# Layer 0's inverse over w on two row halves at once, and two evictions turned so that neighbours in SBUF come first

## The chip, the cores and the metric

The kernel runs on the 8 NeuronCores of one Trainium2 chip. Each core holds all images of the input for layer 0's forward transform and eight own images of depth for everything behind it. The metric is the device time of the slowest core, in microseconds (us). Before the change three runs took 815.94, 816.47 and 819.14 us; the median is 816.47 us.

## The reference, cut to what matters

Four layers, each `x = x + layer(group_norm(x))`, on an input of 64 x 64 x 64 positions with 32 channels. The change touches the end of layer 0 and the end of layer 2.

```python
# layer 0: a spectral convolution; X is the 3-D real FFT of the normalised input, padded to 127 in each direction
out_ft = out_ft.at[:m1, :m2, :m3, :].set(oc1)      # four corners of 16 x 16 x 16 modes, oc2 to oc4 likewise
...
y = jnp.fft.irfftn(out_ft, s=(fft_d, fft_h, fft_w), axes=(0, 1, 2), norm='ortho')
return y[:d, :h, :w, :]
# the four layers
x = x + _L0_conv_ref(_gn(x), L0_conv_w1r, ...)     # x1 in the kernel's words
x = x + _L1_conv_ref(_gn(x), L1_conv_grid, L1_conv_W)   # x2: a spline for each channel
x = x + _L2_conv_ref(_gn(x), L2_conv_W, L2_conv_b)      # x3: a 3 x 3 convolution of signs
x = x + _L3_conv_ref(_gn(x), L3_conv_W)                 # a 2-D spectral convolution
```

Only few modes are kept, so each transform is a matrix product with a small table of cosines and sines. Layer 0's inverse goes over depth, then over h, then over w; the last two are what changes.

## The kernel before, in words

A core works through its phases: layer 0's forward transform of all images, its products with the weights, the inverse over depth, and, from 543 us on, `phase_images`, where the core's eight images go in four pairs `i` = 0 to 3 through the rest of layer 0, layer 1 and layer 2, and where the end of layer 3 stands. A pair is two images; `d2` is the image of the pair.

Inside `phase_images` each engine has its own list of instructions, written out by hand, and they meet in semaphores. For a pair `i` the steps are:

- `back0(i)` (TensorE, L1891): layer 0's inverse over h. The stationary operand is a slice of `IM` (the spectrum of a pair, 64 rows for each image), the moving one the table `gh`. It fills two PSUM banks `PB`, one for each image, and `rows_back` (ScalarE, L1566) copies them to `AI`.
- `back0_w(i, blocks)` (TensorE, L1906): the inverse over w, four blocks of 512 columns; the stationary operand is a slice of `AI`, the moving one the table `gw`. The blocks go through three PSUM banks `PA` in turn, which `conv` and `turn_back` use too; `block_free` waits until the bank's last reader is done.
- `add_x1(i, blocks)` (VectorE, L1678): adds a block of PSUM to `X`, the core's own input, in place. That is x1. A row of `X` holds 64 positions of w times 32 channels.
- `turn(i, blocks)` (TensorE, L1920) transposes x1, `turned` (ScalarE, L1577) copies it to `XT`; `normalise`, `deviations`, `variance1` and `scale_in` (VectorE) and one power on GpSimd make layer 1's group norm; SyncE and GpSimd issue the DMAs (L1352) that copy it four times.
- Layer 1's spline takes 12 tiles `n` for each pair: `clamp` (VectorE, L1755), `square` (ScalarE, L1610, 2 us each), and `add_u` and `add_f` (TensorE, L2010 and L2021). `add_spline` (VectorE, L1768 and L1773) adds the sums after every third tile.
- `signs`, `turn_back` (L1999) and `conv` (L1959) are layer 2; `after_conv(i, blocks)` (ScalarE, L1602) copies its four blocks from `PA` to `X3`, which is ordered by channel first and w second. `forward3` (TensorE, L1974) begins layer 3 on `X3`, and `back_stats` (VectorE, L106) its group norm.

The loop over `i` does layer 1 of pair `i`, the rest of layer 2 and the beginning of layer 3 of pair `i - 1`, and layer 0's end of pair `i + 2`. Pairs 0 and 1 go through layer 0's end ahead of the loop. At the end come `mix3` (L2045), `over_h3` (L2069) and `over_w3` (L2085): layer 3's products and inverse. `over_w3` works on row halves already: 64 rows, 128 stationary columns, 128 moving ones, two halves in turn.

## Time and profile before

| | us |
|---|---|
| median of 3 runs | 816.47 |
| the profiled execution | 815.27 |
| its span on the slowest core (core 0) | 813.5 |
| TensorE busy | 625.4 (77%) |
| VectorE busy | 531.8 (65%) |
| ScalarE busy | 285.9 (35%) |

```profile
span 813.5 us, 20445 instructions; the slowest of 8 cores (802.8 to 813.5 us)
## 2 busy tenths in 40 slices
PE   8899989879963656567665577547999989998686
DVE  3888887667872456656745655737989898774025
ACT  3555555531310110111101111002977758653121
PEclk9999999998995877887878877689999999999779
```

A slice is 20.3 us. `phase_images` begins in slice 27 (from 0). PE is TensorE, PEld its loading of stationary operands, DVE VectorE, ACT ScalarE, POOL GpSimd. A matmul of float32 stands as two records in the trace, and so does its loading.

### The profile page before, as it was taken

How to read it: one execution, taken by the hardware profiler on the slowest of the kernel's cores; microseconds unless marked ns; L12 is line 12 of the kernel's file. 1: busy time of each engine (PE TensorE's matmuls, PEld its weight loads, DVE VectorE, ACT ScalarE, POOL GpSimd, SP SyncE). 2: the span in 40 equal slices, each digit the busy share in tenths (PEclk: the TensorE clock that was granted, in tenths of full speed). 3: DMA queues.
4: the chain of work that ended last, by engine and by line, in shares of the span. 5: the costliest groups of instructions: out<-in, count | busy, mean ns of one | idle time of the engine just before them, and what ended most of it. 6: DMA issues, size and time to landing. Idle time of an engine off the chain costs nothing.

```text
span 813.5 us, 20445 instructions; the slowest of 8 cores (802.8 to 813.5 us)
## 1 busy us (share of the span) xinstructions
PE 625.4 (77%) x8655; PEld 415.2 (51%) x8655; DVE 531.8 (65%) x1081; ACT 285.9 (35%) x478; POOL 284.6 (35%) x320
## 2 busy tenths in 40 slices
PE   8899989879963656567665577547999989998686
PEld 5777777856541333344342344235445544447675
DVE  3888887667872456656745655737989898774025
ACT  3555555531310110111101111002977758653121
POOL 5998896576999500000000000002633214110000
PEclk9999999998995877887878877689999999999779
DMA  8999999599998999999999999934493517450455
GB/s 258 338 337 332 332 337 310 190 326 340 305 334 268 322 346 328 346 340 345 344 340 348 320 348 341 350 110 143 135 246 75 147 34 202 150 156 21 134 141 223
DMA packets 48870, 210.29 MB, mean 259 GB/s; under 512 B 16488, under 2 KB 29384, under 8 KB 35340
## 3 DMA queue, kind: packets, MB, share of 16 engines
q1 hardware_dynamic: 41094, 200.03, 74.6%
q0 software_dynamic: 2496, 6.18, 2.8%
q10 hardware_dynamic: 5190, 2.78, 1.2%
q8 instruction: 69, 1.13, 0.5%
q14 instruction: 21, 0.17, 0.1%
HBM read 183.29 MB, written 9.44 MB: 237 GB/s over the span
## 4 chain that ended last, share of the span: by engine, by line
DMA 30%; PE 29%; DVE 7%; ACT 4%; issue 4%; SPq 4%; POOL 2%; ACTq 1%; DVEq 0%; POOLq 0%
DMA L_w<-in_L_conv_w 27%; PE B_pm L943 7%; PE C_pu L2010 3%; PE C_pf L2021 3%; PE L_pd L325 3%; SPq L780 3%; DMA O_four<-in_L_conv_w 2%; ACT C_square L1610 2%; PE C_pa L2085 2%; POOL C_copies L1352 2%; PE C_pb L1974 1%; DVE C_wk L1755 1%; PE C_pb L2045 1%; PE C_pa L1906 1%; PE C_pa L2045 1%
## 5 line engine op out<-in xcount | busy, mean ns | idle before, releaser
L846 DVE TENSOR_TENSOR B_cross<-B_pm,L_diag 128x1024 f32<-128x1024 f32 x63 | 77.1, 1224 | 118.2 <-PE B_pm L943 116.6
L727 POOL DMA_DIRECT2D K_im<-K_y_last x2 | 1.4, 678 | 263.7 <-ACT K_y_last L810 263.7
L943 PE MATMUL B_pm<-L_w,B_sz 128*32 128x256 f32 x640 | 54.4, 498 | 38.2 <-DMA L_w<-in_L_conv_w 36.4
L851 DVE TENSOR_REDUCE B_r<-B_cross 128x128 f32<-128x1024 f32 x63 | 76.9, 1220 | 2.2
L616 PE MATMUL A_ph<-A_fh,L_once 128*64 128x68 f32 x1664 | 64.7, 225 | 9.4 <-issue 7.4
L943 PE MATMUL B_pm<-L_w,L_shared 128*32 128x256 f32 x576 | 46.8, 482 | 31.7 <-DMA L_w<-in_L_conv_w 31.7
L1610 ACT ACTIVATE C_square<-C_wk,K_shut 128x2048 f32<-128x2048 f32 x32 | 63.2, 1994 | 19.5 <-DVE C_wk L1755 14.5
L616 PEld LDWEIGHTS A_ph<-A_fh,L_once 128*64 128x64 f32 x1664 | 58.8, 137 | 18.6 <-issue 8.7
L810 ACT ACTIVATE L_shared<-L_pd 32x256 f32<-32x256 f32 x64 | 23.9, 374 | 111.6 <-PE L_pd L325 104.7
L436 ACT ACTIVATE L_shared<-A_ph 128x340 f32<-128x340 f32 (+1 forms) x96 | 46.4, 483 | 41.8 <-PE A_ph L616 27.3
L810 ACT ACTIVATE B_sz<-L_pd 32x256 f32<-32x256 f32 x64 | 23.9, 374 | 105.2 <-PE L_pd L325 103.9
L325 PEld LDWEIGHTS L_pd<-L_fd,L_modes 64*128 64x128 f32 x480 | 53.9, 309 | 9.7 <-issue 9.7
L325 PE MATMUL L_pd<-L_fd,L_modes 64*128 64x128 f32 x480 | 56.7, 391 | 0.0
L943 PEld LDWEIGHTS B_pm<-L_w,B_sz 128*32 128x32 f32 x640 | 24.8, 137 | 62.1 <-DMA L_w<-in_L_conv_w 28.1
L2010 PE MATMUL C_pu<-C_square,K_cb 128*32 128x512 f32 x384 | 50.9, 604 | 2.0 <-ACT C_square L1610 1.5
L943 PE MATMUL B_pm<-O_four,L_shared 128*32 128x256 f32 x416 | 31.8, 462 | 25.3 <-DMA O_four<-in_L_conv_w 23.1
L943 PE MATMUL B_pm<-O_four,B_sz 128*32 128x256 f32 x352 | 28.4, 479 | 27.5 <-DMA O_four<-in_L_conv_w 24.9
L943 PEld LDWEIGHTS B_pm<-L_w,L_shared 128*32 128x32 f32 x576 | 22.0, 133 | 52.0 <-DMA L_w<-in_L_conv_w 23.3
L2021 PE MATMUL C_pf<-C_square,K_ca 128*32 128x512 f32 x384 | 47.1, 593 | 0.3 <-DVE C_xt L1773 0.2
L499 POOL COPY L_once<-L_once 128x768 f32<-128x768 f32 (+2 forms) x36 | 42.8, 1242 | 10.1 <-DMA L_once<-in_x 10.1
L1755 DVE TENSOR_SCALAR C_wk<-C_copies,K_low,K_high 128x2048 f32<-128x2048 f32 x32 | 43.8, 1386 | 0.3 <-ACT C_square L1610 0.3
L742 POOL TENSOR_TENSOR L_modes<-L_modes,L_part 128x256 f32<-128x256 f32 x60 | 43.0, 739 | 2.4
(242 smaller groups left out, 1266.1 us busy)
## 6 DMA issues: line engine op xcount, KB each, us to landing
L_w<-in_L_conv_w SPq DMA_DIRECT2D x34, 2048.0 KB, 27.3
O_four<-in_L_conv_w SPq DMA_DIRECT2D x22, 2048.0 KB, 26.9
L_once<-in_x SPq DMA_DIRECT2D x12, 1024.0 KB, 17.0
O_four<-in_x SPq DMA_DIRECT2D x10, 1024.0 KB, 17.5
L_w<-in_x SPq DMA_DIRECT2D x10, 1024.0 KB, 17.7
L_w<-in_L_conv_w SPq DMA_DIRECT2D x12, 512.0 KB, 17.8
C_copies<-C_xt SPq DMA_DIRECT2D x40, 128.0 KB, 4.0
O_four<-in_L_conv_w SPq DMA_DIRECT2D x8, 512.0 KB, 13.7
```

The lines of the kernel that those rows point to most:

```text
L325: ins = pe.matmul(self.pd[:, kg * 128:kg * 128 + 128], by_depth[rows, 4 * quad:4 * quad + 4, :, :, :, kw, ri] .rearrange("p j a c g -> p ( ...
L436: return act.activation(dst, src, ACT.Copy)
L616: ins = pe.matmul(P_h[b][c2 * 64:c2 * 64 + 64, at], XN[n % 2][:, 2 * g + c2], fh[:, :], start=True, stop=True, tile_position=(0, c2 * 64))
L742: pool.tensor_tensor(ours, ours, scratch.rearrange("p (n g) r -> p n g r", g=8), ALU.subtract).then_inc(s_centred, 1)
L810: return act.activation(dst, src, ACT.Copy)
L846: dve.tensor_tensor(cross[:], P_m[u % 2][:, :].rearrange("p (n b) -> p n b", b=8), l0.diag[:].unsqueeze(1).broadcast_to([128, 128, 8]), AL ...
L851: dve.tensor_reduce(R[t % 2][:, 2 * half:2 * half + 2].rearrange("p k s o -> p (k s o)"), cross[:], AX_X, ALU.add).then_inc(s_r, 1)
L943: ins = pe.matmul(P_m[u % 2][kg * 32:kg * 32 + 32, at:at + 256], SZ[kw % 2][:, 2 * half + k2, hh * 4 + kg, 2 * s:2 * s + 2] .rearrange("p ...
L1610: act.activation(QK[n % 4], WK[n % 3], ACT.Square, bias=shut[:, n % KG:n % KG + 1]).then_inc(s_q, 1)
L1755: dve.tensor_scalar(WK[n % 3].rearrange("q (w f) -> q w f", w=4), TT[:, :, b * 512:b * 512 + 512], low[:, g:g + 1], high[:, g:g + 1], ALU. ...
L2010: ins = pe.matmul(PU[w4 * C:w4 * C + C, :], CB[:, g], QK[n % 4][:, w4 * 512:w4 * 512 + 512], start=(g == 0), stop=(g == KG - 1), tile_posi ...
L2021: ins = pe.matmul(PF[w4 * C:w4 * C + C, :], CA[:, g], QK[n % 4][:, w4 * 512:w4 * 512 + 512], start=(g == 0), stop=(g == KG - 1), tile_posi ...
```

## The change

There are four edits.

- **The inverse over h in 32 columns.** each matmul of `back0` has 32 stationary columns (every 16th of `IM`) where it had 64 (every 8th), so a pair takes 64 matmuls and not 32. Each half of the partitions (64 rows) of `AI` now holds both the real and the imaginary parts, 32 rows each, for half of the channels; before, one half held the real and the other the imaginary parts of all.
- **The inverse over w on row halves.** `back0_w` takes 64 rows and 128 moving columns for each matmul, alternately from the lower and the upper half, into two different banks: 16 matmuls for a pair where there were 8 of 128 rows and 256 columns. The two blocks of a pair of blocks end together, so both banks must be free first. The table `gw` has 128 columns, not 256. Where the blocks were issued in pieces of 2, 1 and 1 at tiles 5, 6 and 7, they are issued as 2 and 2 at tiles 5 and 7; for pair 1, ahead of the loop, as 2 and 2 around `spread_first`, not 3 and 1.
- **x1's additions.** `add_x1` walks `X` in runs of four neighbouring channels (4 elements of 4 bytes) and reads PSUM with a step of 128 elements; before, it walked PSUM in order and `X` with a step of 8 elements.
- **Layer 2's eviction.** `after_conv` writes `X3` in runs of 16 neighbours and reads PSUM with a step of 32 elements; before, it read PSUM in order and wrote `X3` with a step of 64 elements.

```diff
-        self.gh, self.gw = pl.sb("gh", [128, 128]), pl.sb("gw", [128, 256])
+        self.gh, self.gw = pl.sb("gh", [128, 128]), pl.sb("gw", [128, 128])
...
-                    act.activation(X3[i][:].rearrange("q (c w) -> q w c", w=W)[:, 16 * b:16 * b + 16],
-                                   block_bank("x3", i, b)[:, :].rearrange("q (w c) -> q w c", c=C), ACT.Copy).then_inc(s_x3, 1)
+                    act.activation(X3[i][:].rearrange("q (c w) -> q w c", w=W)[:, :, 16 * b:16 * b + 16],
+                                   block_bank("x3", i, b)[:, :].rearrange("q (w c) -> q c w", c=C), ACT.Copy).then_inc(s_x3, 1)
...
-                xg = X[i % 2].rearrange("q (w o g) -> q g w o", o=4, g=8)
+                xg = X[i % 2].rearrange("q (w j c) -> q w j c", j=2, c=16)
                 for b in blocks:
                     dve.wait_ge(s_y, 4 * i + b + 1)
-                    part = xg[:, 2 * b:2 * b + 2]
-                    dve.tensor_tensor(part, block_bank("x1", i, b)[:, :].rearrange("q (g w o) -> q g w o", g=2, o=4), part,
+                    part = xg[:, :, :, 4 * b:4 * b + 4]
+                    dve.tensor_tensor(part, block_bank("x1", i, b)[:, :].rearrange("q (n j w) -> q w j n", n=4, j=2), part,
                                       ALU.add).then_inc(s_x1, 1)
...
-                for g in range(8):
-                    for ri in range(2):
-                        for d2 in range(PAIR):
-                            rows = slice(d2 * 64, d2 * 64 + 64)
-                            ins = pe.matmul(PB[d2][ri * 64:ri * 64 + 64, g * 64:g * 64 + 64], IM[i % 2][rows, g::8],
-                                            gh[rows, ri * 64:ri * 64 + 64], start=True, stop=True,
-                                            tile_position=(d2 * 64, ri * 64))
...
+                for at in range(8):
+                    for odd in range(2):
+                        channel = 8 * (at // 4) + 4 * odd + at % 4
+                        for ri in range(2):
+                            for d2 in range(PAIR):
+                                rows, part = slice(d2 * 64, d2 * 64 + 64), odd * 64 + ri * 32
+                                ins = pe.matmul(PB[d2][part:part + 32, at * 64:at * 64 + 64], IM[i % 2][rows, channel::16],
+                                                gh[rows, ri * 64:ri * 64 + 64], start=True, stop=True,
+                                                tile_position=(d2 * 64, part))
...
-                for b in blocks:
-                    block_free(pe, "x1", i, b)
-                    for half in range(2):
-                        ins = pe.matmul(block_bank("x1", i, b)[:, half * 256:half * 256 + 256],
-                                        AI[:, 2 * b + half].rearrange("q h d -> q (h d)"), gw[:, :], start=True, stop=True)
-                    ins.then_inc(s_y, 1)
+                for pair in range(blocks[0] // 2, blocks[-1] // 2 + 1):
+                    for odd in range(2):
+                        block_free(pe, "x1", i, 2 * pair + odd)
+                    for n in range(4):
+                        for odd in range(2):
+                            rows = slice(odd * 64, odd * 64 + 64)
+                            ins = pe.matmul(block_bank("x1", i, 2 * pair + odd)[:, n * 128:n * 128 + 128],
+                                            AI[rows, 4 * pair + n].rearrange("q h d -> q (h d)"), gw[rows, :],
+                                            start=True, stop=True, tile_position=(odd * 64, 0))
+                            if n == 3:
+                                ins.then_inc(s_y, 1)
...
-            back0_w(1, (0, 1, 2))
+            back0_w(1, (0, 1))
             spread_first()
-            back0_w(1, (3,))
+            back0_w(1, (2, 3))
...
-                    if n in (5, 6, 7) and not end(i):
-                        back0_w(i + 2, {5: (0, 1), 6: (2,), 7: (3,)}[n])
+                    if n in (5, 7) and not end(i):
+                        back0_w(i + 2, {5: (0, 1), 7: (2, 3)}[n])
```

TensorE's list ahead of the loop, from the first `back0` on. `C_pb` are the banks `PB`, `C_pa` the banks `PA`, `C_im` and `K_im` the two buffers of `IM`. Before:

```order
L1891 MATMUL C_pb<-K_gh,K_im 64x64 x32
L1906 MATMUL C_pa<-K_gw,C_ai 128x256 x8
L1920 MATMUL C_pb<-K_ident,O_four 128x128 x16
L1891 MATMUL C_pb<-K_gh,C_im 64x64 x32
L1941 MATMUL C_pstat<-C_ms,K_gavg 128x2
```

And now:

```order
L1893 MATMUL C_pb<-K_gh,K_im 32x64 x64
L1911 MATMUL C_pa<-K_gw,C_ai 128x128 x16
L1927 MATMUL C_pb<-K_ident,O_four 128x128 x16
L1893 MATMUL C_pb<-K_gh,C_im 32x64 x64
L1948 MATMUL C_pstat<-C_ms,K_gavg 128x2
```

Nothing is moved here; `back0` has twice the matmuls of half the columns, `back0_w` twice the matmuls of half the rows and half the columns. The mean of pair 0 (`C_ms`) still stands behind `back0(1)`.

TensorE's list in pass `i` = 1, tiles 5 to 8. L2010 and L2021 (later L2017 and L2028) are `add_u` and `add_f`, L1974 (later L1981) is `forward3` of pair 0. Before:

```order
L1906 MATMUL C_pa<-K_gw,C_ai 128x256 x4
L2010 MATMUL C_pu<-C_square,K_cb 32x512 x4
L2021 MATMUL C_pf<-C_square,K_ca 32x512 x4
L1906 MATMUL C_pa<-K_gw,C_ai 128x256 x2
L1974 MATMUL C_pb<-K_fh,C_x 64x64 x32
L2010 MATMUL C_pu<-C_square,K_cb 32x512 x4
L1906 MATMUL C_pa<-K_gw,C_ai 128x256 x2
L1974 MATMUL C_pb<-K_fh,C_x 64x64 x32
```

And now:

```order
L1911 MATMUL C_pa<-K_gw,C_ai 128x128 x8
L2017 MATMUL C_pu<-C_square,K_cb 32x512 x4
L2028 MATMUL C_pf<-C_square,K_ca 32x512 x4
L1981 MATMUL C_pb<-K_fh,C_x 64x64 x32
L2017 MATMUL C_pu<-C_square,K_cb 32x512 x4
L1911 MATMUL C_pa<-K_gw,C_ai 128x128 x8
L1981 MATMUL C_pb<-K_fh,C_x 64x64 x32
```

Block 2 has moved from ahead of `forward3` at tile 6 to tile 7, where it stands beside block 3, behind that block's wait for the addition of block 0.

## Rows read from the trace of the kernel before

**Rows 1.** Cores: span and mean granted clock; medians of the two dies.
```profile
core 0: 813.5 us, clock 0.888
core 1: 802.8 us, clock 0.878
...
die 0 (median of its cores): 810.4 us, clock 0.885
die 1 (median of its cores): 806.5 us, clock 0.887
```

**Rows 2.** Windows: stretch, busy us (records) of each engine, clock, DMA share, GB/s.
```profile
543.00:546.00 3.00, 2.23 (x64) 2.04 (x64) 0.00 (x0) 0.45 (x1) 0.00 (x0) 0.50 0.47 71
...
581.00:600.00 19.00, 17.71 (x138) 6.62 (x130) 18.37 (x36) 15.61 (x12) 8.48 (x10) 1.00 0.61 161
600.00:622.00 22.00, 21.99 (x257) 11.18 (x253) 18.69 (x36) 15.44 (x12) 5.56 (x5) 1.00 0.52 129
622.00:650.00 28.00, 27.11 (x305) 14.47 (x309) 23.41 (x55) 22.72 (x20) 9.18 (x13) 1.00 0.56 151
...
678.70:701.00 22.30, 22.28 (x229) 9.42 (x230) 16.95 (x36) 13.35 (x9) 7.96 (x9) 1.00 0.51 134
701.00:717.80 16.80, 14.54 (x197) 7.50 (x194) 13.24 (x33) 15.35 (x12) 2.25 (x2) 1.00 0.54 174
```

**Rows 3.** Chain of waits: start, us on the chain, engine, tile, line.
```profile
557.70 2.21 PE C_pb L1891 x61
...
595.02 2.10 DVE O_four L1678 x2
...
608.58 2.08 PE C_pb L1891 x63
...
627.22 1.92 PE C_pa L1906 x8
...
631.00 1.06 PE C_pa L1906 x4
...
709.80 1.12 ACT C_x L1602
...
740.75 1.03 ACT C_x L1602
...
796.76 2.03 PE C_pa L2085 x32
```

**Rows 4.** Groups: line, engine, names, shapes, count, busy us, mean ns, idle before.
```profile
L1678 DVE TENSOR_TENSOR O_four<-C_pa,O_four 128x512 f32<-128x512 f32 x16 | 16.8, 1099 | 12.2 <-PE C_pa L1906 12.2
L1743 DVE TENSOR_TENSOR C_z<-C_pb,C_rstd 128x512 f32<-128x512 f32 x8 | 5.4, 690 | 2.1 <-PE C_pb L1990 2.0
L565 DVE TENSOR_REDUCE L_mean<-A_own_mean 128x16 f32<-128x512 f32 x1 | 1.0, 1039 | 0.0
L865 DVE TENSOR_REDUCE B_r<-B_cross 128x64 f32<-128x512 f32 x1 | 0.7, 686 | 0.0
L1768 DVE SCALAR_TENSOR_TENSOR C_ub<-C_pu,C_slope,C_xt 128x256 f32<-128x256 f32 x24 | 10.5, 482 | 4.8 <-PE C_pu L2010 4.8
L742 POOL TENSOR_TENSOR L_modes<-L_modes,L_part 128x256 f32<-128x256 f32 x60 | 43.0, 739 | 2.4
L1602 ACT ACTIVATE C_x<-C_pa 128x512 f32<-128x512 f32 x16 | 16.5, 1074 | 0.9 <-PE C_pa L1959 0.9
L1577 ACT ACTIVATE C_xt<-C_pb 128x512 f32<-128x512 f32 x12 | 6.7, 596 | 13.6 <-PE C_pb L1920 13.6
```

**Rows 5.** Timeline of tiles named in the text: start, busy us, engine, line.
```profile
546.82 6.44 PE L1906 MATMUL C_pa<-K_gw,C_ai 128*128 128x256 f32 x16 [1.30 <-ACT C_ai L1566]
...
632.91 2.14 DVE L1678 TENSOR_TENSOR O_four<-C_pa,O_four 128x512 f32<-128x512 f32 x2
...
707.44 0.63 PE L1999 MATMUL C_pa<-K_ident,O_four 128*128 128x128 f32 x4 [1.16 <-ACT C_x L1602]
...
733.26 2.78 PE L2045 MATMUL C_pb<-C_copies,O_four 128*32 128x32 f32 x128
```

More of the change, by code:

```diff
@@ L1601, in after_conv @@
                     act.wait_ge(s_cv, 4 * i + b + 1)
-                    act.activation(X3[i][:].rearrange("q (c w) -> q w c", w=W)[:, 16 * b:16 * b + 16],
-                                   block_bank("x3", i, b)[:, :].rearrange("q (w c) -> q w c", c=C), ACT.Copy).then_inc(s_x3, 1)
+                    act.activation(X3[i][:].rearrange("q (c w) -> q c w", w=W)[:, :, 16 * b:16 * b + 16],
+                                   block_bank("x3", i, b)[:, :].rearrange("q (w c) -> q c w", c=C), ACT.Copy).then_inc(s_x3, 1)
             def square(i, n):
@@ L1885, in back0 @@
                         pe.wait_ge(free[k], before)
-                for g in range(8):
-                    for ri in range(2):
-                        for d2 in range(PAIR):
-                            rows = slice(d2 * 64, d2 * 64 + 64)
-                            ins = pe.matmul(PB[d2][ri * 64:ri * 64 + 64, g * 64:g * 64 + 64], IM[i % 2][rows, g::8],
-                                            gh[rows, ri * 64:ri * 64 + 64], start=True, stop=True,
-                                            tile_position=(d2 * 64, ri * 64))
-                            if g == 7 and ri == 1:
-                                ins.then_inc(ring, 1)
+                for at in range(8):
[7 more added lines that the diff above has]
+                                                tile_position=(d2 * 64, part))
+                                if (at, odd, ri) == (7, 1, 1):
+                                    ins.then_inc(ring, 1)
             def back0_w(i, blocks):
@@ L2223, in tables @@
     weight = np.where(np.arange(KW) == 0, 1.0, 2.0)[:, None] * sc
-    out["gw0"] = np.concatenate([np.einsum("kw,oq->kowq", weight * t, np.eye(4)).reshape(64, 256) for t in (cw, -sw)])
+    out["gw0"] = np.tile(np.concatenate([np.einsum("kw,oq->koqw", weight * t, two).reshape(32, 128) for t in (cw, -sw)]), (2, 1))
     k3 = np.arange(M3)
```

## The prediction

> **What bounds the kernel now.** First the cores: the slowest is core 0 with 813.5 us, and the dies differ by 0.5% [rows 1], so one core's trace can be read. Everything that changes lies behind 543 us. Next the windows [rows 2]. They are to be read for the engine that fills its stretch. In pass 0 of the loop (581 to 600) VectorE is busy for 18.37 of 19 us and TensorE for 17.71; in pass 1 (600 to 650) TensorE is busy for 49.1 of 50 us; in pass 2 it is full behind 678.7 (22.28 of 22.3 us), and pass 3 begins with 16.8 us in which ScalarE is busy for 15.35. So three engines take turns, and each edit is worth something only where its own engine leads.
>
> Then the chain of waits [rows 3], for whether the changed lines stand on it. `back0` (L1891) stands there ahead of the loop and at 608.58; `back0_w` (L1906) in pass 1 at 627.22 and 631.00 (a third piece of 1.06 follows); x1's additions (L1678) in pass 0, 2.10 us for two; layer 2's evictions (L1602) at 709.80 and at the end at 740.75. All four edits touch the chain. Last the groups [rows 4], for what an instruction costs.
>
> **The inverse over h (slower).** 64 records take 2.08 to 2.21 us on the chain [rows 3], the same at 1.2 GHz (2.23 us at granted clock 0.50, rows 2) as at 2.4 GHz (2.08), so it isn't the array's clock that they wait for. Now there are 128 records with 32 stationary columns. The nearest row is `mix3`: 128 records with 32 stationary columns, read with a step, take 2.78 us [rows 5]. That is +0.6 us for a pair. The other end is the present rate for twice the records, 4.3 us, +2.15 us. Below nothing it can't go: no row has records faster than `mix3`'s. I take +0.6, because the columns are `mix3`'s.
> The Trainium skill, "TensorEngine Tiling (Array Packing)", section Instruction Overhead, says that each matmul has some 60 cycles of overhead on this chip and warns against taking a tiling factor from a dimension that is already small; 60 cycles at 2.4 GHz for each of 128 records would be 3.2 us, an estimate from that page, and +1.05 in place of +0.6 for a pair. The row of `mix3` stands 0.4 us below it.
>
> **The inverse over w (faster).** Before, a pair takes 1.92 + 1.06 + 1.06 = 4.04 us of TensorE at 2.4 GHz [rows 3]. `over_w3` has the new form exactly, 64 rows, 128 and 128 columns, halves in turn, and 32 records of it take 2.03 us. So -2.0 us for a pair. For pair 0 the clock is 1.2 GHz at its start and the 16 records take 6.44 us [rows 5]; there it can be up to 3 us.
>
> **The additions and the evictions.** An addition takes 1099 ns, and two in a row 2.14 us [rows 5]; the same engine with the same 512 elements from PSUM and SBUF neighbours takes 690 (L1743). What makes 1099 is the step in SBUF: the sums of L565 and L865 both read 512 elements of SBUF, L565 with a step of 16 elements in 1039 ns, L865 in order in 686. After the edit the SBUF side has runs of four neighbours, but PSUM is read with a step of 128 elements. No row has such a step; the nearest, L1768, reads PSUM with a step of 2 and takes 482 ns for 256 elements, some of it for its scalar. So the bounds are 690 and 1099 and, dearest row of all, GpSimd's L742 with 739 ns for 256 elements, 1.48 us for 512. I take 690: -0.4 us each. The eviction is the same on ScalarE: 1074 ns with a step in SBUF, 596 in order (L1577), bounds 596 and, by the same row of GpSimd, 1.48 us. I take 596; in a row two of them overlap a little, so I count -0.42 on the path.
> The Trainium skill, "SBUF — State Buffer", section "Door 1: The DMA port swizzle", says that SBUF is served in lines of 16 bytes and PSUM in lines of 8, and that PSUM patterns which aren't contiguous slow matmuls down much. The first half agrees with L565; the second, if it held for reads by VectorE and ScalarE, would leave 1099 and 1074 where they are, the first rival below. L1768 speaks against it: each of its elements already lies in a line of 8 bytes of its own.
>
> **Along the path.**
> - Pair 0, ahead of the loop: `back0(0)` +0.6. The additions came 1.65 us apart, after TensorE at 1.2 GHz. Now blocks 0 and 1 come together, but blocks 2 and 3 wait for the addition of block 0, whose bank block 3 takes; I count -0.6. Then `back0(1)` stands in TensorE's list ahead of the mean of pair 0 and delays it by +0.6; behind it pair 1's four additions (-1.6) are needed before its transposes, and they take that back, but no more, for `clamp` also waits for the spread copies. Sum 0.
> - Pass 0: VectorE leads, four additions: -1.6. TensorE gains 2.0 beside it and so doesn't take over.
> - Pass 1: TensorE leads. `back0(3)` +0.6; the eviction of block 0, for which it waits, -0.4; `back0_w(3)` -2.0. A new wait: blocks 2 and 3 together need the addition of block 0, which stood at 632.91 behind the statistics of layer 3 [rows 5]. TensorE would come to the pair at 633.3 (627.4 + 1.0 + 1.86 + 2.0 + 1.0) and the addition end at 633.9: +0.6, and `add_u`, `add_f` and `forward3` queue behind. Sum -1.2.
> - Passes 2 and 3 have no layer 0 any more. ScalarE leads to `forward3` at 678.7 and 717.8, with four evictions between squares of 2 us; TensorE already waited 1.16 us for the first of them at 707.44 [rows 5]. 4 x 0.42 less 0.1, as `clamp` is due soon: -1.6 each. Then TensorE is full and late next.
> - The end: the last eviction, 1.03 us on the chain [rows 3]: -0.4. The other three lie beside `conv`.
>
> Sum: 0 - 1.6 - 1.2 - 1.6 - 1.6 - 0.4 = -6.4 us. Against the profiled execution, 815.27, that is 808.9. It lies 1.2 us below the median of 816.47, so against the median it is **810.1 us**. The smaller table `gw` is loaded under the weights and costs and gains nothing; if the cover were gone it would still be 64 KB less.
>
> **Rivals.**
> - *Steps in PSUM cost what steps in SBUF cost.* For: no row has a step above 2 elements. Against: L1768. The additions and evictions stay at 1.1 us; pass 1 keeps -2.0 + 0.6 + 0.8 of wait = -0.6, and `back0(1)` isn't taken back, +0.6. Sum 0: 816.5 us. Chance 0.14.
> - *`back0` keeps its rate for a record*, because 64 rows and four tiles set it and not the columns. For: it is the same at both clocks. Against: `mix3`. 1.5 us more for pairs 0, 1 and 3, which stand on the path, and 1.0 for pair 2, behind which the mean of pair 1 waits: +5.5, so 815.6 us. Chance 0.14.
> - *One of the two engines bears the step, the other doesn't.* ScalarE alone gives about -4, 812.5; VectorE alone -2, 814.5. Chance 0.09, about 813.5 us.
> - *Slower: steps in PSUM are dearer than in SBUF.* Place: 18 additions and evictions on the path (4 in pass 0, 1 in pass 1, 4 each in passes 2 and 3, 1 at the end, 4 ahead of the loop). Price by the dearest row: 1.48 us, +0.4 each, 7.2 on top of the first rival: 823.7 us. It decides from 1.3 us for one, where 18 x 0.23 makes 4.1 us. Chance 0.07.
>
> **The numbers.** The forecast has 0.56. Measurements of this kernel tell apart about 0.5%, 4.1 us: faster is below 812.4, slower above 820.6. The forecast's own spread, a microsecond and a half from the base and as much from the terms, leaves 0.04 of its 0.56 above 812.4; the mixed case gives 0.03 and the second rival 0.02 to faster. Together 0.57 faster, 0.36 no change, 0.07 slower. The range must take in both rivals around 816 to leave out no more than 2 in 10: 806.5 to 817.5. The forecast's own is 807 to 813.
>
> **What would show it.** L1678 at about 0.69 us and L1602 at about 0.60 show the evictions; 1.1 us for either shows the first rival or the third. `back0` with 128 records in 2.8 us shows that step, 4.3 the second rival. `back0_w` with 32 records should take 2.0 us in passes 0 and 1, in two pieces of 1.0, the second in pass 1 behind a wait of some 0.6 us for L1678. From 543 us to the end should be 6 us shorter: by 1.6 at the first `add_u` of pass 1, by 2.8 at pass 2, by 4.4 at 678.7. It is wrong if the evictions are quick and passes 2 and 3 aren't shorter, since then it isn't ScalarE that leads there, or if pass 0 keeps its length with quick additions.

## The result, and the profile after

The changed kernel takes 813.29 us (median of 6 runs, 812.14 at the least), the kernel before on the same chip 816.28 us: a ratio of 0.9958, 95% interval 0.9942 to 0.9973. Timed once more later, beside its variants, it gave 0.9955 (0.9935 to 0.9976). By the ratio it gains about 3.5 us. One of its six runs fell in a slower state of the chip (836.50 us), and the ratio leaves it out. The forecast was 810.1 us, a gain of 6.4: the result lies inside its range, but the gain is little more than half of the forecast one. The profiled execution took 813.35 us.

The prices first. Groups of the kernel after, to be read beside [rows 4]: line, engine, names, shapes, count, busy us, mean ns.
```profile
L1678 DVE TENSOR_TENSOR O_four<-C_pa,O_four 128x512 f32<-128x512 f32 x16 | 10.3, 683 | 14.9 <-PE C_pa L1911 14.9
L1602 ACT ACTIVATE C_x<-C_pa 128x512 f32<-128x512 f32 x16 | 9.2, 589 | 2.3 <-PE C_pa L1966 2.3
L1911 PE MATMUL C_pa<-K_gw,C_ai 64*128 64x128 f32 x128 | 13.0, 361 | 2.7 <-DVE O_four L1678 1.4 <-ACT C_ai L1566 1.3
```
The addition fell from 1099 to 683 ns, the eviction from 1074 to 589. Both are at the lower bound. Here VectorE and ScalarE walk PSUM with a step of 128 and of 32 elements at no extra cost.

Now TensorE ahead of loop 0. Timeline of the kernel after, core 7: start, busy us, tiles, shape, count, and in brackets the idle time before and what ended it. Lines: `back0` 1893, `back0_w` 1911, transposes 1927, mean 1948, variance 1953, spread 1940.
```profile
543.22 2.08 PE L1893 MATMUL C_pb<-K_gh,K_im 64*32 64x64 f32 x128 [4.28 <-DMA K_im<-K_y_last]
546.58 2.08 PE L1911 MATMUL C_pa<-K_gw,C_ai 64*128 64x128 f32 x16 [1.28 <-ACT C_ai L1566]
549.48 2.08 PE L1911 MATMUL C_pa<-K_gw,C_ai 64*128 64x128 f32 x16 [0.82 <-DVE O_four L1678]
552.94 3.77 PE L1927 MATMUL C_pb<-K_ident,O_four 128*128 128x128 f32 x16 [1.37 <-DVE O_four L1678]
557.49 2.07 PE L1893 MATMUL C_pb<-K_gh,C_im 64*32 64x64 f32 x128 [0.78 <-ACT C_xt L1577]
562.11 0.59 PE L1948 MATMUL C_pstat<-C_ms,K_gavg 128*128 128x2 f32 x2 [2.55 <-issue]
563.56 0.60 PE L1953 MATMUL C_pstat<-C_sv,K_gsum 128*128 128x8 f32 x2 [0.86 <-DVE C_sv L1707]
564.09 2.08 PE L1911 MATMUL C_pa<-K_gw,C_ai 64*128 64x128 f32 x16
567.53 1.22 PE L1940 MATMUL C_pb<-C_xt,K_spread 32*128 32x512 f32 x2 [1.36 <-DVE C_xt L1726]
...
569.54 2.08 PE L1911 MATMUL C_pa<-K_gw,C_ai 64*128 64x128 f32 x16
```
The same stretch of the kernel before, core 0, behind the 6.44 us of [rows 5]:
```profile
554.43 1.09 PE L1920 MATMUL C_pb<-K_ident,O_four 128*128 128x128 f32 x8 [1.18 <-DVE O_four L1678]
555.77 1.14 PE L1920 MATMUL C_pb<-K_ident,O_four 128*128 128x128 f32 x8 [0.25 <-ACT C_xt L1577]
557.70 2.15 PE L1891 MATMUL C_pb<-K_gh,C_im 64*64 64x64 f32 x64 [0.78 <-ACT C_xt L1577]
559.78 0.38 PE L1941 MATMUL C_pstat<-C_ms,K_gavg 128*128 128x2 f32 x2
561.02 0.39 PE L1946 MATMUL C_pstat<-C_sv,K_gsum 128*128 128x8 f32 x2 [0.86 <-ACT C_ai L1566]
561.26 2.84 PE L1906 MATMUL C_pa<-K_gw,C_ai 128*128 128x256 f32 x12
564.77 0.70 PE L1933 MATMUL C_pb<-C_xt,K_spread 32*128 32x512 f32 x2 [0.67 <-DVE C_xt L1726]
```
`back0` with 128 records takes 2.08 us, less than its 64 did (2.23). So neither inverse costs more by itself. Yet the mean of pair 0 stands at 562.11 instead of 559.78, and the spread at 567.53 instead of 564.77. Two things are to be seen. The transposes, the mean and the spread take 3.77, 0.59 and 1.22 us where they took 2.24, 0.38 and 0.70: the clock. And 2.55 us ahead of the mean TensorE waits for nothing that the profile shows ("issue"). Windows of after, columns as in [rows 2], with the clock in third place from the end:
```profile
546.00:557.00 11.00, 7.93 (x48) 6.60 (x48) 3.87 (x6) 2.48 (x5) 0.00 (x0) 0.50 0.45 125
557.00:564.00 7.00, 3.10 (x132) 2.80 (x132) 2.12 (x7) 1.46 (x3) 0.00 (x0) 0.50 0.57 169
```
and of before:
```profile
549.00:553.00 4.00, 4.00 (x12) 3.08 (x10) 2.83 (x3) 0.00 (x0) 0.00 (x0) 0.58 0.52 213
553.00:557.00 4.00, 2.49 (x18) 1.70 (x16) 2.07 (x4) 1.62 (x4) 0.00 (x0) 1.00 0.02 8
557.00:564.00 7.00, 5.45 (x80) 4.76 (x80) 4.25 (x15) 1.67 (x4) 0.73 (x1) 1.00 0.63 173
```
Before, TensorE worked 6.44 us without a break and then had 2.4 GHz (1.00); after, its two bursts of 2.08 us have 0.82 us between them, and on this core it stays at 1.2 GHz (0.50) until past the spread. On all eight cores the transposes take 3.4 to 3.8 us from the first to the last where they took 2.49, and the spread's first calls 1.22 where they took 0.70; in between, at `back0(1)` and the mean, three of the eight have 2.4 GHz.

A third thing stands behind the spread. VectorE's additions of pair 1, of the kernel after (core 7), of before (core 0), and of the variant with both evictions alone (below; core 7):
```profile
571.65 1.29 DVE L1678 TENSOR_TENSOR O_four<-C_pa,O_four 128x512 f32<-128x512 f32 x2 [2.73 <-PE C_pa L1911]
```
```profile
564.89 4.02 DVE L1678 TENSOR_TENSOR O_four<-C_pa,O_four 128x512 f32<-128x512 f32 x4
```
```profile
563.21 0.69 DVE L1678 TENSOR_TENSOR O_four<-C_pa,O_four 128x512 f32<-128x512 f32 x1 [0.24 <-PE C_pa L1906]
```
After, VectorE stands still for 2.73 us until TensorE has done the slow spread and the two blocks behind it; only then come the additions, the first `clamp` and pair 1's transposes. From the start of the spread to the first square it is 9.5 us (median of the cores), before it was 7.2, and with both evictions alone 6.0.

One core's times of one execution mix with the start of the stretch, which differs between the cores by 7 us and more. So all kernels are compared by landmarks: for each core the start of an instruction less the start of the first `back0` matmul, then the median of the eight cores, then the difference to the kernel before. That is worked out from the starts in the traces, in us:
```
                     mean   first   pass 1  pass 2  pass 3  last     end
                     pair 0 square  begins  begins  begins  square
changed               +1.6   +4.2    +2.1    +0.4    -1.1    -2.6   -3.8
changed, again        +2.0   +4.4    +2.6    +0.8    -0.7    -2.2   -4.6
x3's eviction alone   -0.2   -0.3    -0.3    -0.8    -2.2    -3.7   -3.6
both evictions        -0.5   -2.0    -2.0    -2.5    -4.0    -5.5   -6.1
TensorE's form alone  +2.9   +6.0    +5.8    +4.6    +4.5    +4.5   +3.2
before, split         +3.3   +3.9    +5.9    +9.9    +9.9    +9.9  +10.1
changed, warmed       -2.6   -0.7    -2.1    +1.3    -0.2    -1.7   -3.6
changed, mean first   -0.4   +8.2    +6.7    +5.0    +3.5    +2.0   +1.4
changed, shifted      -0.2   +1.7    -0.1    +4.6    +3.4    +2.0   +1.9
 " shifted + warmed   -3.7   -1.3    -3.1    +0.9    +0.2    -1.3   -1.9
both forms            -0.6   -1.8    -2.1    -3.9    -5.4    -6.9  -10.4
before, shifted        0.0   +0.9    +0.5    +0.5    +0.8    +0.9   -2.0
```
The first line is the result in small: 4.2 us lost ahead of the loop, then 2.1, 1.7, 1.5 and 1.5 us won in passes 0 to 3, and 1.2 behind them.

### The profile page after: what moved, and what is told of

It reads as the page before. It is cut to its first block, busy times and chain, and to the rows that moved or that the text cites. A ratio compares the mean times of both kernels' runs of the same rounds, so it can differ in the third digit from the quotient of the medians.

```text
span 811.5 us, 21091 instructions; the slowest of 8 cores (800.8 to 811.5 us)
## 1 busy us (share of the span) xinstructions
PE 625.8 (77%) x8975; PEld 412.9 (51%) x8975; DVE 524.1 (65%) x1081; ACT 280.0 (35%) x478; POOL 282.1 (35%) x320
## 3 DMA queue, kind: packets, MB, share of 16 engines
q10 hardware_dynamic: 5190, 2.78, 1.2%
q8 instruction: 71, 1.16, 0.6%
## 4 chain that ended last, share of the span: by engine, by line
PE 31%; DMA 30%; DVE 9%; issue 4%; SPq 3%; POOL 2%; ACT 1%; ACTq 0%; DVEq 0%; POOLq 0%
DMA O_four<-in_L_conv_w 16%; DMA L_w<-in_L_conv_w 14%; PE B_pm L943 7%; PE C_pf L2028 4%; PE C_pu L2017 4%; PE L_pd L325 3%; SPq L780 3%; PE C_pb L1981 2%; POOL C_copies L1352 1%; PE C_pa L2092 1%; PE C_pa L1966 1%; PE C_pb L2052 1%; DVE C_wk L1755 1%; PE C_pa L2052 1%; PE C_pb L1995 1%
## 5 line engine op out<-in xcount | busy, mean ns | idle before, releaser
L943 PE MATMUL B_pm<-L_w,B_sz 128*32 128x256 f32 x640 | 52.4, 484 | 34.1 <-DMA L_w<-in_L_conv_w 33.1
L2017 PE MATMUL C_pu<-C_square,K_cb 128*32 128x512 f32 x384 | 51.5, 612 | 2.0 <-ACT C_square L1610 1.1
L943 PE MATMUL B_pm<-O_four,L_shared 128*32 128x256 f32 x416 | 35.1, 500 | 22.5 <-DMA O_four<-in_L_conv_w 20.5
L2028 PE MATMUL C_pf<-C_square,K_ca 128*32 128x512 f32 x384 | 47.6, 597 | 0.3 <-DVE C_xt L1773 0.2
```

Source lines behind the costliest of these rows:

```text
L943: ins = pe.matmul(P_m[u % 2][kg * 32:kg * 32 + 32, at:at + 256], SZ[kw % 2][:, 2 * half + k2, hh * 4 + kg, 2 * s:2 * s + 2] .rearrange("p ...
L2017: ins = pe.matmul(PU[w4 * C:w4 * C + C, :], CB[:, g], QK[n % 4][:, w4 * 512:w4 * 512 + 512], start=(g == 0), stop=(g == KG - 1), tile_posi ...
L2028: ins = pe.matmul(PF[w4 * C:w4 * C + C, :], CA[:, g], QK[n % 4][:, w4 * 512:w4 * 512 + 512], start=(g == 0), stop=(g == KG - 1), tile_posi ...
```

## The experiments

**Which part gains, which loses.** Four edits of the kernel before or after. The eviction of x3 alone:
```diff
-X3[i][:].rearrange("q (c w) -> q w c", w=W)[:, 16 * b:16 * b + 16], ... "q (w c) -> q w c"
+X3[i][:].rearrange("q (c w) -> q c w", w=W)[:, :, 16 * b:16 * b + 16], ... "q (w c) -> q c w"
```


> Only layer 2's eviction is turned (runs of 16 neighbours in SBUF, a step of 32 elements in PSUM); TensorE and the additions are as before. If ScalarE leads ahead of forward3 in passes 2 and 3, as forecast, this alone gives -1.5 us in each of them, -0.4 in pass 1 and -0.4 at the end: -3.5 to -4 us against before, 812.5 us. The rival, that the gain of these passes in the changed kernel came from TensorE's new form, gives under -1 us.

Measured: 811.71 us, ratio 0.9948 (0.993 to 0.9966). That edit alone is worth about what the whole change is worth; 1.4 and 1.5 us of it lie in passes 2 and 3.

Both evictions, with TensorE's form and the layout of before (so the additions write runs of two neighbours):
```diff
 (on top of it, in the additions)
-xg = X[i % 2].rearrange("q (w o g) -> q g w o", o=4, g=8);  part = xg[:, 2 * b:2 * b + 2]
+xg = X[i % 2].rearrange("q (w o g) -> q w o g", o=4, g=8);  part = xg[:, :, :, 2 * b:2 * b + 2]
```


> Both evictions are turned, TensorE's inverse over h and w is as before; the additions walk SBUF in runs of two neighbours and PSUM with a step of 256 elements. Forecast's theory (each edit brings its own, TensorE's edits bring about -1): about the changed kernel's time plus 1, 814 us. Theory that TensorE's new form costs more ahead of the loop (about 4 us up to the first square, from the clock and from code) than it brings in passes 0 and 1: -5 to -6.5 us against before, 810 to 811 us, so faster than the changed kernel; the first square then stands no later than before, counted from the first matmul of the inverse over h.

Measured: 810.28 us, 0.9923 (0.9899 to 0.9948), an addition at 686 ns. Without TensorE's part the change gains nearly twice as much (6.3 us by the ratio).

TensorE's form alone (after, with both copies walking PSUM in order and SBUF with its step):

> TensorE's new form alone; both evictions walk PSUM in order and SBUF with steps, as before. Forecast's theory: -1 to 0 us against before. Theory of the cost ahead of the loop: the first square 4 us later than before, counted from the first matmul of the inverse over h, passes 0 and 1 some 1 to 2 us shorter, in all +2 to +3 us, 818.5 to 819 us.

Measured: 818.77 us, 1.0038 (1.0017 to 1.006): slower. The first square is 6.0 us late, and the two passes that do layer 0 give back 0.1 and 1.3.

The last of the four asks whether the number of records makes the stop ahead of the mean. Before, with each `back0` matmul cut in two along its moving columns:
```diff
-PB[d2][..., g * 64:g * 64 + 64],  gh[rows, ri * 64:ri * 64 + 64]
+for part in range(2): at = g * 64 + part * 32
+    PB[d2][..., at:at + 32],  gh[rows, ri * 64 + part * 32:ri * 64 + part * 32 + 32]
```


> The kernel before, with each matmul of the inverse over h issued as two with 32 moving columns: 64 matmuls (256 records with their loading) for a pair, nothing else. Code theory (TensorE's instructions arrive in blocks of 256 records, and a burst of 256 records in 2 us empties one): TensorE stands idle for 1.2 to 2.9 us without a semaphore ahead of the mean of pair 0, as in the changed kernel, and the first square is 1.5 to 2.5 us later than before; +1.5 to +3 us in all. Clock theory (the delay comes from TensorE at 1.2 GHz alone): the mean of pair 0 is under 0.7 us later, and the total within 1 us of before.

Measured: 826.04 us, 1.0094 (1.0059 to 1.0129). It did not answer its question, for it was dear in itself. Timeline, core 0:
```profile
543.98 4.11 PE L1893 MATMUL C_pb<-K_gh,K_im 64*64 64x32 f32 x128 [4.62 <-DMA K_im<-K_y_last]
```
128 records with 64 stationary columns take 4.11 us, with 32 stationary columns 2.08. At 1.2 GHz a record of `back0` is priced by its stationary columns, 32 ns and 16 ns, and not by the 64 or 32 that move (64 and 64, before: 2.23 us for 64 records, 35 ns). That is why twice the records cost nothing in the change.

**Clock or order.** After, with nine matmuls of 128x128 float32 into a free bank ahead of the first `back0`:
```diff
+for n in range(9): pe.matmul(PU[:, 0:128], ident[:, :], fh[:, :], start=True, stop=True)
 back0(0)
```


> The changed kernel, and 9 matmuls of 128x128 float32 more into a PSUM bank that nobody has yet (their result is overwritten), put ahead of the first back0, in the 4.28 us in which TensorE idles there for the row transfer. Theory A (the clock): the four microseconds that the changed kernel loses up to the first square come from TensorE being at 1.2 GHz all through that stretch, since its two bursts of back0_w(0) no longer keep it busy without a break. Then the warmed engine has its 16 transposes in about 2.3 instead of 3.8 us, the first square comes 1.5 to 2.5 us earlier than in the changed kernel, and the time is 811 to 812 us (ratio to before 0.994). Theory B (code supply and order): the loss is the idle time without a semaphore ahead of the mean and the addition that now stands behind the spread; then the clock changes little of it, the first square is under 0.7 us earlier and the time is 813 to 813.5. It could also be that the clock rises and falls again before the transposes: then the rows show 1.2 GHz there, and the run says nothing on the price.

Measured: 814.15 us, 0.998 (0.9958 to 1.0002). In total it misses both theories' numbers, as the nine stood behind a barrier that ends only 0.5 us before the rows arrive; their 4.18 us delay the start. Behind the start the mean came 4.2 us earlier than in the changed kernel and the first square 4.9, more than the clock was thought to give. But by the middle of pass 1 that was lost again. There was a new stop there, of 3.0 to 3.9 us on six of the cores, and the one ahead of the mean was gone: the kernel has 36 records more.

The mean of pair 0 ahead of `back0(1)`:
```diff
-back0(1)
 mean1_tensor(0)
+back0(1)
```


> The changed kernel with the mean of pair 0 ahead of back0(1) instead of behind it. Theory B: TensorE's idle time without a semaphore (1.2 to 2.9 us) belongs to the 256 records of back0(1) that stand ahead of the mean; with the mean first, the chain mean, variance, normalise, square is free of it: the mean comes 1.5 to 3 us earlier after the start of back0(0), the first square 1.5 to 2.5 us earlier, and the time is 811 to 812 us. Theory A (clock alone): the mean moves by the length of back0(1) at most where it was late for it, under 1 us, and the time stays at 813 to 813.5. A rival: mean first makes back0(1) and with it the additions of pair 1 later, VectorE's work for pair 1 falls between the steps of pair 0's normalisation, and nothing is won.

Measured: 815.97 us, 0.9997 (0.9974 to 1.0019). It missed: the mean came 2 us earlier, the first square 4 us later. Timeline, core 2:
```profile
554.21 0.38 PE L1948 MATMUL C_pstat<-C_ms,K_gavg 128*128 128x2 f32 x2 [2.27 <-DVE C_ms L1693]
554.52 1.97 PE L1893 MATMUL C_pb<-K_gh,C_im 64*32 64x64 f32 x126
562.57 0.42 PE L1893 MATMUL C_pb<-K_gh,C_im 64*32 64x64 f32 x2 [6.08 <-issue]
```
This is the row that decides for a theory. TensorE stops for 6.08 us inside 128 equal matmuls, two before their end, with no wait for a semaphore there. The stop moved neither with the mean nor with `back0`. Counted from the kernel's start over all of TensorE's instructions in the trace (matmuls, weight loads and its waits for semaphores), it stands at record 10939, as in the changed kernel, where that record belongs to the mean. The others agree: the changed kernel and every variant of it stop at 16059, 16315, 16571 and 16827 (a record more or less), and most at 12219 too. All these lie 256, or a multiple of it, apart, and before has six stops on the same grid, from 15291 to 16571. **Theory C**: TensorE's instructions come in blocks of 256. The page of the profile has a queue for it, of before and of after:
```profile
q8 instruction: 69, 1.13, 0.5%
```
```profile
q8 instruction: 71, 1.16, 0.6%
```
71 packets of 1.16 MB are 16384 bytes each, and 18330 records in the changed kernel make 71.6 blocks of 256.
The Trainium skill, "Vector Engine (DVE) Microarchitecture Reference", section Instruction fetch and dispatch (NX sequencer), has an instruction of VectorE at exactly 64 bytes. If TensorE's are as long, which is an estimate from that page, 256 of them are 16384 bytes, and the packets here have that size.

The packets' times in the trace give the rhythm. Worked out from them, core 7 of the changed kernel, us:
```
block from record   began    packet sent   landed   next block began
10683               557.46   559.42        560.53   562.11
15803               754.91   756.34        757.80   759.38
16827               771.67   773.62        774.69   776.16
```
In these three a packet is sent 1.4 to 2.0 us after a block began, takes 1.1 to 1.5, and the next block starts 1.5 to 1.6 us after it landed: 4.5 to 4.7 us from block to block. `back0(1)` in its new form is 256 records in 2.07 us, so it uses up a block in less than half the time that the next one needs.

**Theory C and the clock, apart.** After, with 20 matmuls of two columns ahead of the first `back0`, 80 records, and the same with 36 of the 80 being the nine warming ones:
```diff
+for n in range(20): pe.matmul(PU[:, 0:2], ident[:, :], fh[:, 0:2], start=True, stop=True)
 back0(0)
```


> The changed kernel, and 20 matmuls of two moving columns more (80 records of TensorE, some 1.5 us of its idle 4.28 ahead of the first back0; the bank is overwritten later). They move every later instruction of TensorE 80 records on against the record numbers 10939, 12219, 16059, 16315 and on, at which TensorE stood still without a semaphore in the changed kernel and in its variants alike. Theory C (TensorE's instructions arrive in blocks of 256 records, and the densest 256, a back0 of the changed form, are used up before the next block has come): the standstill of 1.6 to 2.9 us ahead of the mean of pair 0 goes, since the block's end now lies inside back0(1), behind slower work; the mean comes 1.5 to 2.5 us earlier after the start of back0(0) than in the changed kernel, the first square 1.5 to 2.5 us earlier (from +4.4 to about +2.3 against before), and the time is 810 to 811.5 us. TensorE's clock stays at 1.2 GHz through the stretch. Theory A (the clock alone): nothing moves, 812 to 813.3.

> The changed kernel with the same 80 records more, but 36 of them the nine 128x128 float32 matmuls that stood right ahead of back0(0) in the warmed variant, so that against the kernel with the 80 short records only TensorE's clock differs. If the clock has its own price, the pieces of back0_w(0) take 1.16 instead of 2.08 us and the mean comes 1 to 2.5 us earlier than in that kernel; what is left of it at the first square is 0 to 2 us, as the clock is down again by the spread (1.22 us a call in the warmed variant). Time 809 to 811 us; if it equals the kernel with the short records within 0.5 us, the clock in this stretch costs nothing that arrives at the end.

Measured: 824.64 us, 1.0097 (1.0069 to 1.0126), and 823.73 us, 1.0085 (1.0052 to 1.0118). Both totals missed, for two reasons. A matmul with two moving columns and 128 stationary ones took 0.43 us here, so the 20 took 8.66 and not 1.5. And the shift that freed the mean of pair 0 put the end of a block on the mean of pair 2, in pass 1. Timeline of the shifted kernel, core 7:
```profile
541.91 8.66 PE L2098 MATMUL C_pu<-K_fh,K_ident 128*128 128x2 f32 x40 [3.76 <-PEq L686]
...
564.77 2.07 PE L1893 MATMUL C_pb<-K_gh,C_im 64*32 64x64 f32 x128 [0.78 <-ACT C_xt L1577]
566.78 0.58 PE L1948 MATMUL C_pstat<-C_ms,K_gavg 128*128 128x2 f32 x2
...
623.29 0.37 PE L1948 MATMUL C_pstat<-C_ms,K_gavg 128*128 128x2 f32 x1 [4.45 <-issue]
```
Ahead of the loop it did what theory C says. The mean follows `back0(1)` without a gap, and the first square is 2.5 us earlier than in the changed kernel (+1.7 against +4.2). The clock is 1.2 GHz as there on this core (2.07 and 0.58 us), and on all cores up to the transposes; at the mean five of the eight have 2.4 GHz, three in the changed kernel. The stop of 4.45 us again stands at record 12219. With the warming, the same piece at 2.4 GHz, core 7:
```profile
549.03 1.16 PE L1911 MATMUL C_pa<-K_gw,C_ai 64*128 64x128 f32 x16 [1.28 <-ACT C_ai L1566]
...
553.55 1.09 PE L1927 MATMUL C_pb<-K_ident,O_four 128*128 128x128 f32 x8 [1.38 <-DVE O_four L1678]
```
The first square came 3.1 us earlier than in the shifted kernel, and the end 3.8. But that is what an engine at 2.4 GHz from the start gives, and not what the change took away. Of it, 2.3 us are there before the transposes of pair 0 begin, in `back0(0)` and `back0_w(0)`, which the kernel before began at 1.2 GHz as well; and it does not reach the spread, whose first calls take 1.22 us with the warming too. From the spread to the first square it is 9.8 us, no shorter than in the changed kernel (9.5).

So the 4.2 us are to be added up along the landmarks, medians of the cores, against before:
```
                                         changed   shifted   shifted + warmed   both evictions
transposes of pair 0 begin                -1.1      -1.1         -3.3              -0.5
back0(1) begins                           +0.2      +0.2         -3.3              -0.5
mean of pair 0                            +1.6      -0.2         -3.7              -0.5
spread begins                             +1.7      -0.5         -4.0              -0.8
first square                              +4.2      +1.7         -1.3              -2.0
```
In the changed kernel 1.05 us are won up to the transposes; the transposes at the lower clock lose 1.3, and 1.4 go between the start of `back0(1)` and the mean (the stop costs 1.9, and 0.5 of it comes back from the quicker `back0(1)`, as the shifted kernel shows). Another 2.5 go behind the start of the spread, where the slow spread and the piece of two blocks stand. That last part is in all three kernels of the table that have TensorE's new form (2.3 to 2.6). How it divides between the clock (some 1 us, as the spread takes 2.1 us in all where it took 1.1) and the cut in two and two was not tried apart.

What brings the clock up stays open too. Ahead of `back0(0)`, 4.18 us of matmuls with 128 moving columns were followed by pieces at 2.4 GHz, 8.66 us of matmuls with two moving columns by pieces at 1.2. The two bursts after are shorter in sum than the one before (4.16 against 6.44 us) and have a break between them; no run has the one without the other.

**Does the supply explain the end?** The kernel before, with 17 such short matmuls (68 records):

> The kernel before with nothing but 17 matmuls of two moving columns more ahead of the first back0 (68 records of TensorE in its idle time there), which is the distance, modulo 256, by which the kernel with both forms has moved the records of the mixing of the second layer. Theory C: in that stage the standstills without a semaphore stand at record numbers 15291, 15547, ... 16571 in before (six of 1.3 to 2.0 us) and at 15803 to 16827 in the kernel with both forms (five); shifted by 68, before has five as well, the stretch from the last convolution's eviction to the inverse over h of the second layer becomes 2 to 3.5 us shorter, and the time is 813 to 814.5 us, ratio 0.997, although it does more work. If the shorter stage in the kernel with both forms came from its TensorE form, nothing changes: 815.6 to 816.5.

Measured: 820.16 us, 1.0038 (1.0017 to 1.006); the 17 took 7.4 us in place of none. Behind the start it is 2.0 us faster than before: 0.9 are lost up to the last square and 2.9 won behind it. Of these, 1.9 lie between the last eviction of x3 and the inverse over h of layer 3, in the mixing, whose work is unchanged (35.6 us instead of 37.5, medians of the cores). That is just under the 2 to 3.5 expected; the total of 813 to 814.5 missed by the price of the short matmuls. The reason given missed too: all six stops still stand, some of them shorter, where five were expected. Timeline of `mix3`, before, core 3:
```profile
760.79 2.63 PE L2045 MATMUL C_pa<-C_copies,O_four 128*32 128x32 f32 x127 [1.34 <-issue]
766.04 2.69 PE L2045 MATMUL C_pa<-C_copies,O_four 128*32 128x32 f32 x127 [2.63 <-issue]
```
After each 127 or 128 matmuls (256 records with their weight loads) TensorE stops: the stage runs at the speed of its instructions' arrival. What differs is the time from block to block, worked out from the starts of records 15547 and 16571, four blocks apart, and with it the length of the stage, from the last eviction of x3 to the inverse over h of layer 3. Medians of the cores:
```
records added ahead of the mixing,        us from                 us of
modulo 256                                block to block          the stage
  0  before; x3's eviction; both; split   4.50, 4.71, 4.60, 4.27  37.5, 38.1, 37.8, 37.7
 68  before shifted; both forms           4.20, 4.06              35.6, 35.2
134  changed, twice; TensorE's form alone 4.01, 3.99, 3.92        35.3, 35.0, 35.2
     changed, mean first                  4.14                    35.9
170  changed, warmed                      3.98                    35.9
214  shifted; shifted + warmed            4.47, 4.41              37.6, 37.4
```
The stage has two lengths, 37.4 to 38.1 us and 35.0 to 35.9, and kernels with the same shift have the same one whatever else is in them. The time from block to block goes with it, but for the split kernel (4.27). Each figure is of one profiled execution. Why the rhythm depends on where in the loop the borders lie is open.

**Both forms in one kernel.** TensorE's old form for pairs 0 and 1, ahead of the loop, the new one for pairs 2 and 3:
```diff
+FULL_ROWS = 2
 def back0(i):      if i < FULL_ROWS: ... (loop of before) ... return
 def back0_w(i, b): if i < FULL_ROWS: ... (loop of before, gw[:, 0:256]) ... return
-back0_w(1, (0, 1));    spread_first();  back0_w(1, (2, 3))
+back0_w(1, (0, 1, 2)); spread_first();  back0_w(1, (3,))
```


> Both forms in one kernel: pairs 0 and 1, whose inverse stands ahead of loop 0, in the form of before on TensorE (128 and 16 records, whole K of 128, additions in neighbours of two), pairs 2 and 3 in the changed form; x3's eviction turned. The table over w has 384 columns instead of 128. If the changed TensorE form costs only ahead of the loop and wins inside passes 0 and 1, this is the fastest: about 1 to 2 us below the kernel with both evictions alone (810.3), so 808.5 to 809.5, ratio 0.990. If in the passes TensorE's form is worth nothing (its engine has room there), it equals that kernel: 810 to 811. If the loss of the changed form also arises in the passes (the wait for the addition of block 0 between the halves), it is slower than that: 811 to 812.5.

Measured: 805.64 us, 0.9882 (0.9849 to 0.9916), beside the changed kernel at 0.9955 on the same chip. It beats both kernels, before by some 9.6 us. Timeline, core 1:
```profile
546.74 6.71 PE L1927 MATMUL C_pa<-K_gw,C_ai 128*128 128x256 f32 x16 [1.29 <-ACT C_ai L1567]
554.23 1.09 PE L1953 MATMUL C_pb<-K_ident,O_four 128*128 128x128 f32 x8 [0.79 <-DVE O_four L1681]
...
630.28 1.16 PE L1937 MATMUL C_pa<-K_gw,C_ai 64*128 64x128 f32 x16 [0.61 <-DVE O_four L1685]
```
Ahead of the loop the long burst, 2.4 GHz and the cut in three and one are back (6.0 us from the spread to the first square); in pass 1 the pair's pieces of 1.16 us are kept, with the wait of 0.61 for the addition. Against both evictions alone (column by column of the table) TensorE's new form is worth 1.4 us by pass 2, and 3 more come in the mixing, where it has no part. The kernel before, moved by 68 records, says where those are from: here the records stand 324 further on, which is 68 modulo 256, and moved so it gains 1.9 there without any change. So about 3 of the 9.6 us come from where the blocks' borders fell. It was forecast at 808.5 to 809.5, without that.

The changed kernel run again with these three:

> The changed kernel again, on the same chip as the three variants: 813.3 us, ratio 0.996, first square 4.2 us later after the start of back0(0) than before.

Measured: 811.93 us, 0.9955 (0.9935 to 0.9976), first square +4.4: as expected in ratio. The stop at 12219 is absent here on cores 0 and 7, where the first execution had 1.5 and 1.9 us; the one at 10939 was there in both.

## Why the prediction was right and wrong

- **The inverse over h, +0.6 a pair.** No dearer, and -0.15 instead: 2.08 us for 128 records at 1.2 GHz, and 1.6 to 1.8 at 2.4 where it was 2.15. The bound "below nothing it can't go" was wrong: `mix3`'s row of 2.78 us, taken as the fastest records, was no floor. It has weights of 128 rows where `back0` has 64; whether that is the reason no run shows. The second rival (4.3 us) fell.
The Trainium skill, "TensorEngine Tiling (Array Packing)", section Instruction Overhead, was quoted there for 60 cycles a matmul, 3.2 us by an estimate from it at 2.4 GHz; the trace doesn't agree, with 2.08 us at 1.2 GHz.
- **The inverse over w, -2.0 a pair.** Nearly as forecast in the passes: 1.16 us a piece where 1.0 was worked out, 2.3 for a pair against 4.04, so -1.7.
- **Additions 690, evictions 596 ns.** 683 and 589. The first, third and fourth rivals fell by this alone.
The Trainium skill, "SBUF — State Buffer", section "Door 1: The DMA port swizzle", was weighed there for its PSUM lines of 8 bytes; for reads by VectorE and ScalarE this trace shows no such price, at steps of 512 and 128 bytes.
- **Passes, -1.6, -1.2, -1.6, -1.6.** Measured -2.1, -1.7, -1.5, -1.5. The wait in pass 1 for the addition of block 0 was there, 0.57 us where 0.6 was worked out:
```profile
637.81 1.16 PE C_pa L1911 x16
```
(chain of waits of after; the timeline has [0.57 <-DVE O_four L1678] on it.) In passes 2 and 3 ScalarE did lead, as x3's eviction alone shows.
- **The end, -0.4.** -1.2 behind the last square. That is luck, and no gain of the change's own work: the mixing's blocks come 4.0 us apart instead of 4.5, and the stage is 35.3 us long instead of 37.5. Without it the kernel would have gained some 2 us less, an estimate from these two lengths. About 1 us of it is lost again between the last square and the last eviction of x3; why stays open.
- **Ahead of the loop, sum 0.** This is the step that failed: it measured +4.2. Each instruction's price in it was right or too high. What it left out was what the new form does to TensorE's surroundings. First, it priced the two bursts at 1.2 GHz and then went on with the old durations for the transposes, the mean and the spread, although those were 2.4 GHz rows that stood behind 6.44 us without a break. Now they stand behind two bursts of 2.08 us with 0.82 between, and the transposes alone take 1.3 us more. Second, it charged 128 records by their time on the array alone, and not by their arrival: 2.5 us at the first square. Third, it held that pair 1's cheaper additions take the delay back. They can't, as VectorE waits 2.73 us for TensorE: the spread is slow, and behind it stand two blocks where only block 3 stood. From the spread to the first square it takes 9.5 us instead of 7.2.

A loss of 4.2 us that was put at nothing stands against 0.8 more than forecast from the passes and 0.8 more from the end. That the time still lies in the range is not this sum's merit: the forecast's own range, 807 to 813, just misses 813.29, and the wider one reaches to 817.5 to take in two rivals at 816 that both fell.

What stays open: why the block behind record 10939 came 6.08 us late where the mean stood ahead of `back0`. Its packet was sent 6.0 us after the block began, not 2. TensorE had waited there for the mean, and VectorE's addition tile was being loaded by a transfer of 1 MB meanwhile; neither was tried apart. That stops lie a multiple of 256 records apart is shown by the kernels that moved the program under them; that the next block's request waits for the present one to begin is read from the packets' times only.

## What to carry to other kernels

Price a change of TensorE's form twice: its instructions, and what clock and instruction supply they leave for those behind them. A burst that is shorter and cut by a wait can be followed by a stage at 1.2 GHz where there was 2.4, and 256 records (matmuls, weight loads and waits together) that are over before the next 256 have arrived make a stop that the chain of waits calls "issue"; look for it where instructions became smaller and more. Where one form is better in a busy loop and worse in a stage that starts cold, keep both: here that gained 9.6 us against 3.5, though about 3 of the 9.6 came from the place of the blocks' borders. So compare variants stage by stage, as a stage that nobody touched can differ by 2 us.

## What the runs showed of the hardware

- Where TensorE had nothing to wait for but instructions, 256 records took 3.9 to 4.7 us in the mean (one packet of 16384 bytes each), though 256 records of `back0` run in 2.07 us. In two kernels with the same work, 68 useless records ahead of it made the mixing 1.9 us shorter (35.6 us instead of 37.5).
- `back0`'s records cost by their stationary columns: 128 of them 4.11 us with 64, 2.08 with 32, at 1.2 GHz.
- A float32 matmul of 128 stationary and 2 moving columns took 0.43 us at 1.2 GHz: 8.66 us for 20. The rows behind those 8.66 us were at 1.2 GHz still, those behind 4.18 us of matmuls with 128 moving columns at 2.4.
- ScalarE and VectorE read PSUM at steps of 32 and 128 float32 elements as fast as in order (589 and 683 ns for 512), while with a step on the SBUF side they took 1074 and 1099.
